# Two more filler matmuls in each step of a recurrence

## The diff under test

`keep_busy()` is called twice instead of once behind `minus_x`, and once more ahead of the wait for `u_row`. No wait, no buffer and no other instruction changes.

```diff
                     pe.wait_ge(y_saved, LEAD + t)
                     minus_x(t)
                     keep_busy()
+                    keep_busy()
                     pe.wait_ge(e_copied, t + 1)
                     to_inner()
...
                     last.then_inc(mg_ready, 1)
                     s_update((1, 2))
 
+                    keep_busy()
                     pe.wait_ge(ur_ready, t + 1)
                     mm(sp_bank[:, 0:N + 1], spread_u[:, :], u_row[:, :], start=True, stop=True).then_inc(spread_ready, 1)
                     s_update((3,)).then_inc(s_ready, 1)
```

## What the kernel has to compute

```python
def step(carry, inp):
    S, m = carry
    xi, ki, qi, di = inp
    eps = di / (1.0 + di * jnp.sum(ki * ki, axis=-1, keepdims=True))
    err = jnp.einsum('bdn,bn->bd', S, ki) - xi
    grad = (eps * err)[..., None] * ki[:, None, :]
    m = BETA * m + grad
    S = S - ALPHA * jax.vmap(_newton_schulz)(m)   # one iteration
    y = jnp.einsum('bdn,bn->bd', S, qi)
    return ((S, m), y)
```

## The kernel as it stood

| what | value |
|---|---|
| median of 3 runs | 1341.68 us (1331.11 to 1368.22) |
| the profiled execution | 1324.07 us, span 1322.5 us |
| mean granted TensorE clock in the span | 0.818 |
| TensorE matmuls busy | 1184.8 us (90% of the span) |
| VectorE, GpSimd, ScalarE busy | 819.4, 438.8, 330.9 us |
| copies of `e_c` (L944), one a step | 112, the first at 96.7 us, the last at 873.1 us |
| g (L953) waited for `to_inner` (L493) | 36.9 us, 58 times |
| spreading of u (L542) waited for `u_row` (L961) | 16.3 us, 54 times |

### Profiler output for the unedited kernel

The page is one execution under the profiler, slowest core; times in us unless marked ns, Lnnn a source line. Parts: engine busy times, 40 slices in busy tenths (PEclk is TensorE's granted clock), DMA queues, the critical chain, the costliest instruction groups (busy, mean ns, idle before and its releaser), DMA issues.

```text
span 1322.5 us, 26119 instructions
## 1 busy us (share of the span) xinstructions
PE 1184.8 (90%) x7867; PEld 800.9 (61%) x7867; DVE 819.4 (62%) x3916; ACT 330.9 (25%) x679; POOL 438.8 (33%) x755
## 2 busy tenths in 40 slices
PE   4869899999999999989999988988999999889993
PEld 2336666666666666656666665666666666655552
DVE  5497777666756666677766778773566555542224
ACT  1251212211111212222121122211444444431221
POOL 0004544544544444454444455430111111120112
PEclk9887977655757765787775799799999999979997
DMA  3037000000000000000000000005000000420012
GB/s 123 2 135 258 0 0 0 0 0 0 0 0 0 0 0 0 0 0 0 0 0 0 0 0 0 0 0 208 18 19 18 17 17 0 192 75 16 36 44 72
DMA packets 12391, 41.41 MB, mean 31 GB/s; under 512 B 3072, under 2 KB 6896, under 8 KB 10544
## 3 DMA queue, kind: packets, MB, share of 16 engines
q1 hardware_dynamic: 10256, 35.61, 7.3%
q0 software_dynamic: 2112, 5.51, 1.2%
HBM read 37.38 MB, written 5.56 MB: 32 GB/s over the span
## 4 chain that ended last, share of the span: by engine, by line
PE 66%; DVE 18%; issue 7%; POOL 4%; ACT 2%; DMA 2%; POOLq 0%; DVEq 0%; SPq 0%; ACTq 0%
PE bank L498 7%; PE bank L597 6%; PE bank L478 6%; PE bank L520 4%; PE bank L535 3%; PE bank L483 3%; PE bank L581 3%; PE bank L554 3%; PE bank L605 3%; PE bank L488 2%; PE bank L546 2%; POOL m_g L1453 2%; PE bank L768 2%; PE bank L735 2%; PE bank L793 2%
## 5 line engine op out<-in xcount | busy, mean ns | idle before, releaser
L498 PE MATMUL bank<-m_b,p_bd 128*128 128x128 f32 x904 | 247.5, 390 | 0.6 <-issue 0.6
L1446 POOL TENSOR_TENSOR outer<-m_g,arena 128x512 f32<-128x512 f32 x112 | 141.6, 1264 | 309.1 <-DVE m_g L953 309.1
L498 PEld LDWEIGHTS bank<-m_b,p_bd 128*128 128x128 f32 x904 | 179.2, 261 | 39.4 <-issue 38.6
L1292 ACT ACTIVATE cols<-cols 128x1 f32<-128x1 f32 x112 | 22.7, 203 | 538.9 <-DVE cols L975 538.9
L546 PE MATMUL bank<-ident,m_g 128*128 128x128 f32 x448 | 129.9, 363 | 28.4 <-POOL m_g L1453 28.4
L478 PE MATMUL bank<-block_ones,ident 128*128 128x128 f32 x448 | 138.1, 400 | 0.0
L1453 POOL TENSOR_TENSOR m_g<-m_g,outer 128x384 f32<-128x384 f32 x112 | 123.4, 1102 | 8.8
L1065 DVE TENSOR_REDUCE arena<-bank 112x1 f32<-112x375 f32 x128 | 69.9, 547 | 79.3 <-PE bank L597 78.6
L597 PE MATMUL bank<-tables,arena 128*112 128x375 f32 x256 | 104.6, 492 | 9.3 <-ACT arena L1324 7.1
L546 PEld LDWEIGHTS bank<-ident,m_g 128*128 128x128 f32 x448 | 84.6, 203 | 45.4 <-POOL m_g L1453 38.6
L478 PEld LDWEIGHTS bank<-block_ones,ident 128*128 128x128 f32 x448 | 90.2, 250 | 30.4 <-issue 30.4
(11 more groups left out here) (237 smaller groups left out, 2218.8 us busy)
## 6 DMA issues: line engine op xcount, KB each, us to landing
tables<-in_w_r SPq DMA_DIRECT2D x8, 1536.0 KB, 11.2
arena<-ks_dram SPq DMA_DIRECT2D x4, 1792.0 KB, 11.4
arena<-in_ctx_t SPq DMA_DIRECT2D x8, 375.0 KB, 3.2
rows_dram<-in_c_zero SPq DMA_DIRECT2D x1, 1792.0 KB, 16.5
arena<-rows_dram POOLq DMA_DIRECT2D x14, 128.0 KB, 2.4
out_dram<-w_out POOLq DMA_DIRECT2D x14, 128.0 KB, 2.0
arena<-in_w_shared SPq DMA_DIRECT2D x1, 1536.0 KB, 8.0
mask_i<-in_mask SPq DMA_DIRECT2D x8, 187.5 KB, 3.6
```

The lines of the kernel that those rows point to most:

```text
L498: last = mm(st_bank[:, c * P:(c + 1) * P], flat_p, m_b[:, c, :], start=False, stop=False, skip_group_check=True)
L1446: nc.gpsimd.tensor_tensor(outer[:, :, :].rearrange("p c (n b) -> p c n b", b=B), spread(g_a, 2, N), spread(ks_all[:, bass.ds(t, 1), :].rea ...
```

## On the chip

The edit saved 4.2% of the run time.

The changed kernel takes 1279.43 us (median of 4 runs, 1278.37 to 1282.98), the kernel before, in the same call, 1354.95 us (1331.11 to 1373.21). The ratio, which is taken over the quicker executions of each kernel, is 0.958, with a 95% interval of 0.951 to 0.965: faster by 4.2% (the medians alone would give 5.6%). The kernel before spreads widely, and its time goes with the granted clock: over the later executions of it in this study the clock in the whole span lay between 0.739, at 1382.96 us, and 0.896, at 1269.43 us. The changed kernel spreads by less than 0.4%, at a clock of 0.927 to 0.934.

A forecast was written before the change was run, and what follows sets the result against it. The loop was taken as bound by a TensorE, VectorE and GpSimd chain, its length set by TensorE's clock. All steps fast gave 1324 - 84 = 1240 us, a tenth slow adds 30; forecast 1262 us, range 1237 to 1375 us.

The forecast's parts named there:

- The prices of the fillers: Loop step: two added fillers make a fast step about 6.24 us and a slow one about 8.9 us.
- The count of slow steps: Loop of 111 steps: a tenth stay slow, which puts back 11 x 2.7 = 30 us.
- Denser slow steps should end sooner: Half-clock steps of the loop: with TensorE fuller, slow stretches end sooner; no size of its own.
- Two fillers in gaps should remove most falls: TensorE gaps at full clock: filling them removes most clock falls; with all steps fast, 84 us less.
- Its own sum: Whole kernel: 1240 us with all steps fast, plus 30 us for a tenth slow; the stated forecast was 1262 us.
- One premise: Loop before the change: most full-clock stretches last several steps, so the margin looks small.
- The strongest way to slower: Loop: clock keeps its mix, fillers only cost 61 us, to about 1400 us; slower by over 2% had chance 0.26.
- The rival that only the longer fast step counts: Loop, posed with the follow-up runs: a step of 6.20 instead of 6.02 us shifts against clock-setting times; no chance given.

## Review

### Why the time fell, and what the prediction had right and wrong

The main cause of the 4.2%: the granted TensorE clock of the recurrence rose from 0.72 to 0.93. Half-clock time went from 56% of the loop to 14%, and the loop from 776.4 to 724.4 us, although a step got longer at either level. In steps: at 6.02 and 8.06 us a step, the loop before was about 57 fast and 54 slow ones; at 6.21 and 8.91 us, the loop after is about 100 fast and 11 slow ones. Some 43 steps changed level, worth 43 x 2.04 = 88 us; the fillers cost 100 x 0.19 + 11 x 0.85 = 28 us. That leaves 60 us, and the trace shows 52 us; the counts are good to a step or two, as the clock is read to two digits and also changes within steps. The half-clock time shrank in two ways: the clock fell 6 times in the loop and no longer 17 times, and the stretches of 48 to 72 us, 4 of the 17, are gone.

- **The prices of the fillers: right.** The forecast put a fast step at 6.24 us and a slow one at 8.9 us; the trace has 6.21 and 8.91 us. It took the filler ahead of the spreading of u as free at full clock: added alone, it left the fast step at 6.0 to 6.1 us.
- **The count of slow steps: right.** A tenth of the steps was to stay slow, 11 of 111; it is 11 or 12. That tenth was set without a row to work it out from, so its closeness is in part luck. The loop was to take 693 + 30 = 723 us and took 724.4 us. The forecast of 1262 us lies 17 us below the measured 1279.43 us. Its own sum, 1240 + 30, gives 1270 us; of the other 9 us some 7 lie behind the loop, where the profiled execution took 456.1 us from the last copy of `e_c` on, against 449.4 us before. One premise was off: most full-clock stretches before were said to last several steps, and most last 14 us, some two steps, or less.
- **"Denser slow steps should end sooner": wrong as a reason.** In the changed kernel they did end sooner, after 14 us each behind the loop's first 23 us. But with the filler beside the first alone, a slow step has more matmul work than before, and yet the half level mostly lasted 126 to 167 us at a time, the loop clock fell to 0.57, and the kernel took 1439.70 us against 1332.35 us. Half-clock stretches that are all short go with a slow step of 8.9 us; before, with 8.06 us, 13 of 17 were short. In all four kernels with two added matmuls a step (one at each place, both beside the first, both ahead of the spreading of u, and one at each place with the second cut to 16 columns) no stretch of the half level behind the loop's first 34 us was longer than 14 us (with both ahead of the spreading of u there was none). With one, a slow step of 8.5 us, the half level lasted 31 to 65 us beside brief dips (ahead of the spreading of u) or mostly 126 to 167 us (beside the first filler). The kernel with 16 columns has the changed kernel's slow step, 8.91 us, with fewer columns moved, so the columns of that filler don't decide how long the half level lasts. The length of the step, or the place of the matmuls in time, may; the runs don't separate the two.
- **"Two fillers in gaps should remove most falls": right, 17 falls became 6, but one of the two fillers doesn't stand in a gap.** The filler beside the first delays the spreading of e by 0.2 us; the one ahead of the spreading of u fills a wait. With both fillers in that wait, the fast step was 6.08 us, the clock didn't fall again after the loop's first 6 us, and the kernel took 1229.51 us against 1354.07 us, ratio 0.938. With both beside the first, the loop clock was 0.89 and the kernel took 1315.64 us. How long the full level holds did change with the columns moved: with the second filler cut to 16 columns, full-clock stretches shrank from 72 to 109 us to mostly 10 or 34 us, and the time was 1314.35 us, against 1279.43 us.
- **The strongest way to slower** was that the clock keeps its mix and the fillers are only paid for. The filler beside the first alone did worse than that, so the risk was real, and the two together weren't the sum of each alone: +8% for that one, a change too small to tell from the spread for the other (1296.10 against 1332.35 us), -4.2% together.
- **The rival that only the longer fast step counts** is out: with the filler beside the first alone the fast step was 6.2 us, as in the changed kernel, and the loop clock fell to 0.57. A VectorE operation in place of the matmuls left the loop clock at 0.71, but made the fast step only 0.08 us longer.

Why a slow step of 8.5 us keeps the half level so long, and one of 8.9 us doesn't, is not shown. Some rhythm between the step and the changes of the clock is a guess that no run here tested. At the same 8.5 us the half level mostly lasted 126 to 167 us with the filler beside the first and 31 to 65 us with the one ahead of the spreading of u, so the length of the slow step alone doesn't decide it.

### What to carry to other kernels

Where the profile shows TensorE's clock going back and forth inside a loop, work out a step's length at each level and the share of steps at each before pricing a filler: here two fillers of 0.2 to 0.4 us each moved some 43 steps to a level at which a step is 2 us shorter. Try fillers first where TensorE waits at full clock, not on the path: both in the wait for `u_row` gave 1229.51 us, both on the path 1315.64 us. Try numbers and places together, since one filler may lose what two gain, and judge by several executions, because the level mix of such a kernel differs from one to the next.

### What the runs showed of the hardware

- The clock's answer to added work isn't monotone: with none, one and two more matmuls beside the first filler the loop clock of the profiled execution was 0.72, 0.57 and 0.89.
- At half clock TensorE shows as busy throughout and its clock still wasn't raised: with the filler beside the first alone, busy 158.69 of 160 us at a clock of 0.50 in one stretch.
- In the kernel before, the longest wait of TensorE in a step at full clock is 0.71 or 0.72 us by its weight loads, for m, and the clock fell all the same. One such wait:

```profile
606.56 0.20 PEld L546 LDWEIGHTS bank<-ident,m_g 128*128 128x128 f32 x2 [0.71 <-POOL m_g L1453]
```

- The Trainium skill, page "TensorE: Matmul & The Clock Gate", section "A second HAM failure mode: psum-queue depth-cycling", tells of a kernel where short idles between groups of matmuls send the clock back and forth between its two levels; the trace agrees, with 0.50 and 1.00 in turn and no longer wait than 0.72 us at full clock, though no run here shows that these waits alone bring the clock down.
- The kernel before took from 1269.43 to 1383.58 us over all runs of this study; its quickest execution is quicker than the changed kernel's median. With both fillers ahead of the spreading of u, where the clock didn't fall in the loop after its first 6 us, the spread was 1227.04 to 1233.93 us.
